# Two-layer metaformer on one core: half of delta and delta*u on GpSimd, earlier decay spreads, norm statistics on 128 columns, z projected before x

### Which function is being tuned?

```python
def _ln(x, w, b):
    mu = x.mean(-1, keepdims=True)
    var = x.var(-1, keepdims=True)
    return (x - mu) / jnp.sqrt(var + EPS) * w + b

def _mamba(xc, ...):                       # L = 4096 tokens, di = 64, N = 16
    xin, z = jnp.split(u @ in_proj_w.T, 2, axis=-1)
    xin = silu(causal_conv4(xin) + conv1d_b)
    dt, Bm, Cm = jnp.split(xin @ x_proj_w.T, [R, R + N], axis=-1)
    delta = jax.nn.softplus(dt @ dt_proj_w.T + dt_proj_b)
    A = -jnp.exp(A_log)
    dA = jnp.exp(delta[..., None] * A)
    dBu = delta[..., None] * Bm[:, :, None, :] * xin[..., None]
    h = dA_t * h + dBu_t                   # scan over the tokens
    y = einsum('bdn,bn->bd', h, C_t) + D_skip * xin
    return y * silu(z) @ out_proj_w.T
```

### Which lines change?

Norm: the gathered rows are now 4 groups of 4 rows, 128 columns wide (NJ = 4), so gather and spread are twice as many matmuls of half the width, and square root and reciprocal are half as wide. Projection: z's four quarters first, starting when two quarters of the normed input are there; dt's first two quarters wait only for the silus whose banks they use. Delta: quarters 0 and 1 stay on VectorE, 2 and 3 go to GpSimd, ahead of its work in the first chunk. The first B and C copies of pair 0 move from ScalarE to VectorE, ahead of delta. In pair 1, VectorE finishes the last y of pair 0 ahead of delta, not after it. TensorE spreads the first two decays' delta ahead of the first delta*u.

```diff
+NJ = 4
+HB = BANK // NJ
+GW = 32 + NJ - 1
...
-                for j in range(2):
+                for j in range(NJ):
+
+                    g = P + NJ - 1 - j
                     for k in (2 * (q % 2), 2 * (q % 2) + 1):
                         at = (k % 2) * BANK + j * HB
-                        mm = pe.matmul(PS[32 * k:32 * (k + 1), 4 * (q // 2), 0:HB], ones[:, P + 32 * j:P + 32 * (j + 1)],
-                                       ch(sq, q)[:, at:at + HB], start=(j == 0), stop=(j == 1))
+                        mm = pe.matmul(PS[32 * k:32 * (k + 1), 4 * (q // 2), 0:HB], ones[:, g:g + 32],
+                                       ch(sq, q)[:, at:at + HB], start=(j == 0), stop=(j == NJ - 1))
...
-                for j in range(2):
+                for j in range(NJ):
                     for k in range(4):
                         mm = pe.matmul(PS[:, 4 * h + k, j * HB:(j + 1) * HB],
...
-                    p, q = i % 2, i // 2
+
+                    p, q = i % 2, (i // 2 + NQ) % (2 * NQ)
...
-                        if first and p == 0:
-                            for i in range(4):
-                                bc_act(tk, par, i, BC_FIRST[i])
...
+                        for i in range(4):
+                            dve.wait_ge(bc_ps, t0 * 4 + (i + 1))
+                            dve.tensor_copy((BS, CS)[i // 2][:, 0, i % 2, :], PS[:, BC_FIRST[i], :]).then_inc(bc_copied, 1)
+                    if p:
+                        y_dve(t0 - 1, (NTC - 1) * TC, 1, 0)
+                    for q in range(2):
                         dve.wait_ge(dt_log, k + (q + 1))
                         if p == 0:
                             dve.wait_ge(dt_relu, n + (q + 1))
                         dve.tensor_tensor(ch(DEL, q), ch(DEL, q), ch(DU, q), ALU.add).then_inc(delta_ready, 1)
-                        if q:
-                            dve.wait_ge(delta_ready, k + q)
-                            dve.tensor_tensor(ch(DU, q - 1), ch(DEL, q - 1), ch(XIN[p], q - 1), ALU.mult).then_inc(du_ready, 1)
-                    dve.wait_ge(delta_ready, k + NQ)
-                    dve.tensor_tensor(ch(DU, NQ - 1), ch(DEL, NQ - 1), ch(XIN[p], NQ - 1), ALU.mult).then_inc(du_ready, 1)
-                    if p:
-                        y_dve(t0 - 1, (NTC - 1) * TC, 1, 0)
+                        dve.wait_ge(delta_ready, b * (NPAIR * 2) + (p * 2 + q + 1))
+                        dve.tensor_tensor(ch(DU, q), ch(DEL, q), ch(XIN[p], q), ALU.mult).then_inc(du_ready, 1)
...
+                    for q in range(2, NQ):
+                        pool.wait_ge(dt_log, b * (NPAIR * NQ) + (p * NQ + q + 1))
+                        if p == 0:
+                            pool.wait_ge(dt_relu, b * NQ + (q + 1))
+                        pool.tensor_tensor(ch(DEL, q), ch(DEL, q), ch(DU, q), ALU.add).then_inc(delta_pool, 1)
+                        pool.wait_ge(delta_pool, b * (NPAIR * 2) + (p * 2 + q - 1))
+                        pool.tensor_tensor(ch(DU, q), ch(DEL, q), ch(XIN[p], q), ALU.mult).then_inc(du_pool, 1)
...
-                pe.wait_ge(xnorm_ready, n + NQ)
-                for q in range(2 * NQ):
-                    if q >= 2:
-                        pe.wait_ge(silu_ready, b * (4 * NQ) + (2 * q - 2))
+                for step in range(2 * NQ):
+                    q = (step + NQ) % (2 * NQ)
+                    if step < 2:
+
+                        pe.wait_ge(xnorm_ready, n + 2 * (step + 1))
+                    if step >= 2:
+                        pe.wait_ge(silu_ready, b * (4 * NQ) + (2 * step - 2))
...
-                pe.wait_ge(silu_ready, b * (4 * NQ) + 4 * NQ)
                 for p in range(NPAIR):
                     if p == 0:
-                        project(w_dt[:, :], XIN[0], lambda q: None, dt_ready)
+
+                        project(w_dt[:, :], XIN[0], lambda q: pe.wait_ge(silu_ready, b * (4 * NQ) + (4 * NQ - 2 + q // 2 * 2)),
+                                dt_ready)
...
                     def chunk_pe(tk, c, par, first=False, last=False):
                         for k in range(NS // 2):
+                            if first and k == 0:
+
+                                if p:
+                                    pe.wait_ge(scanned, tk * NS - 2)
+                                for s in range(2):
+                                    spread(DEL, c, s, dA[s % 4], delta_spread)
+                                pe.wait_ge(du_ready, b * (NPAIR * 2) + (p * 2 + 1))
+                                for s in range(2):
+                                    spread(DU, 0, s, dU[s % 2], du_spread)
```

More of the change, by code:

```diff
@@ L30 @@
 BANK = 512
-HB = BANK // 2
+NJ = 4
+HB = BANK // NJ
+GW = 32 + NJ - 1
 DI, NS, R = 64, 16, 2
@@ L127, in build @@
         ident = sb(ctx, "ident", [P, P])
-        ones = sb(ctx, "ones", [P, 3 * P + 64])
+        ones = sb(ctx, "ones", [P, P + GW + NJ * P])
         seg_mask = sb(ctx, "seg_mask", [P, 4])
@@ L282, in build @@
         du_ready = sem("du_ready")
+        delta_pool = sem("delta_pool")
+        du_pool = sem("du_pool")
         bc_ps = sem("bc_ps")
@@ L423, in norm_pe @@
                 pe.wait_ge(s.rstd, n + 2 * (h + 1))
-                for j in range(2):
+                for j in range(NJ):
                     for k in range(4):
                         mm = pe.matmul(PS[:, 4 * h + k, j * HB:(j + 1) * HB],
-                                       ones[32 * k:32 * (k + 1), P + 64 + j * P:P + 64 + (j + 1) * P],
+                                       ones[32 * k:32 * (k + 1), P + GW + j * P:P + GW + (j + 1) * P],
                                        rows_of(sq, h)[32 * k:32 * (k + 1), :], start=True, stop=True)
@@ L980, in _ @@
                             dve.tensor_scalar(ch(DEL, q), pq(q), v("dt_b"), 0.0, ALU.add, ALU.max).then_inc(dt_relu, 1)
-                    for q in range(NQ):
+                        for i in range(4):
[4 more added lines that the diff above has]
+                    for q in range(2):
                         dve.wait_ge(dt_log, k + (q + 1))
@@ L1434, in chunk_pe @@
                                 pe.wait_ge(bc_copied, tk * 4 + 4)
-                            if k == 7 and c % 2 and not last:
-                                pe.wait_ge(du_ready, b * (NPAIR * NQ) + p * NQ + (c + 3) // 2)
+                            if k == 7 and c == 1:
+                                pe.wait_ge(du_ready, b * (NPAIR * 2) + (p * 2 + 2))
+                            elif k == 7 and c % 2 and not last:
+                                pe.wait_ge(du_pool, b * (NPAIR * 2) + (p * 2 + (c - 1) // 2))
                             for s in (2 * k, 2 * k + 1):
-                                spread(DEL, c, s, dA[s % 4], delta_spread)
+                                if not (first and k == 0):
+                                    spread(DEL, c, s, dA[s % 4], delta_spread)
                                 if s + 2 < NS:
@@ L1464, in _ @@
                     if p == 0:
-                        pe.wait_ge(dt_log, b * (NPAIR * NQ) + NQ)
+                        pe.wait_ge(dt_abs, b * (NQ + NTC) + NQ)
                         pe.wait_ge(dt_relu, n + NQ)
@@ L1468, in _ @@
                             spread_bc(0, i, BC_FIRST[i])
-                    pe.wait_ge(du_ready, b * (NPAIR * NQ) + p * NQ + 1)
-                    for s in range(2):
-                        spread(DU, 0, s, dU[s % 2], du_spread)
+                    pe.wait_ge(delta_ready, b * (NPAIR * 2) + (p * 2 + 1))
                     for c in range(NTC):
@@ L1787, in norm_tables @@
 def norm_tables():
-    gather, spread = np.zeros((P, 2, 32)), np.zeros((P, 2, P))
-    for j in range(2):
-        gather[:, j, j] = 1.0 / P
+    gather, spread = np.zeros((P, GW)), np.zeros((P, NJ, P))
+    gather[:, NJ - 1] = 1.0 / P
+    for j in range(NJ):
         spread[j::32, j, :] = 1.0
-    return np.concatenate([np.full((P, P), 1.0 / P), gather.reshape(P, 64), spread.reshape(P, 2 * P)], 1).astype(np.float32)
+    return np.concatenate([np.full((P, P), 1.0 / P), gather, spread.reshape(P, NJ * P)], 1).astype(np.float32)
 def spectrum_tables():
```

### Where does the old version spend its time?

How to read it: one execution, slowest core, us unless ns; L and a number is a source line. 1 busy time by engine, 2 the same in 40 slices (tenths; PEclk the granted TensorE clock), 3 DMA queues, 4 the chain that set the end, 5 groups by cost and what they waited for, 6 DMA issues and landing times.

```text
span 5061.4 us, 89487 instructions
## 1 busy us (share of the span) xinstructions
PE 4078.0 (81%) x31512; PEld 1978.7 (39%) x31512; DVE 3396.9 (67%) x3378; ACT 2314.1 (46%) x3171; POOL 1600.8 (32%) x1542
## 2 busy tenths in 40 slices
PE   3787888787787878878788499999999987866667
PEld 1311123211142211331112277777777757333343
DVE  3599986699975999659997354555545531678642
ACT  1466542665435656346654254555445530343420
POOL 0088950598802989108894000000000000000000
PEclk8999999899998999989999799999999995888889
DMA  5000001000010000100001622222222237000008
GB/s 143 0 1 1 1 34 34 1 1 1 34 34 1 1 1 1 68 0 1 1 1 34 260 85 91 91 95 84 93 89 97 87 136 141 9 1 1 1 18 315
DMA packets 163611, 264.10 MB, mean 52 GB/s; under 512 B 16608, under 2 KB 117088, under 8 KB 158496
## 3 DMA queue, kind: packets, MB, share of 16 engines
q1 hardware_dynamic: 163360, 260.93, 15.7%
HBM read 163.90 MB, written 96.99 MB: 52 GB/s over the span
## 4 chain that ended last, share of the span: by engine, by line
PE 61%; DVE 13%; issue 12%; ACT 7%; DMA 4%; SPq 2%; DVEq 1%; POOL 1%; ACTq 0%; POOLq 0%
PE PS L1414 9%; PE PS L1567 9%; PE PS L1585 9%; PE PS L1406 5%; PE PS L1421 5%; PE PS L410 4%; DVE XB L1030 3%; PE PS L1536 2%; PE PS L1390 2%; PE PS L1608 2%; ACT PS L730 2%; DVE HT L948 2%; PE PS L1357 2%; PE PS L1497 2%; PE PS L1521 1%
## 5 line engine op out<-in xcount | busy, mean ns | idle before, releaser
L1286 POOL TENSOR_TENSOR hc<-XB,CS 128x512 f32<-128x512 f32 x512 | 555.6, 1091 | 1077.7 <-DVE XB L1030 1069.1
L730 ACT ACTIVATE PS<-PS,a_neg 128x512 f32<-128x512 f32 x1024 | 633.6, 658 | 558.8 <-PE PS L1414 558.8
L1414 PE MATMUL PS<-DEL,sel 32*128 32x512 f32 x2048 | 612.5, 671 | 304.1 <-ACT dus L737 135.8
L785 ACT ACTIVATE G<-PS 128x1024 f32<-128x1024 f32 x544 | 558.9, 1080 | 238.2 <-PE PS L1567 232.5
L1414 PE MATMUL PS<-DU,sel 32*128 32x512 f32 x2048 | 616.3, 676 | 17.4 <-DVE DU L988 17.4
L1088 DVE COPY G<-PS 128x1024 f32<-128x1024 f32 x480 | 557.8, 1218 | 62.6 <-PE PS L1567 62.6
L1567 PE MATMUL PS<-VP,M 64*128 64x256 f32 x8192 | 575.9, 290 | 29.1 <-ACT YS L792 21.4
L1567 PEld LDWEIGHTS PS<-VP,M 64*128 64x128 f32 x8192 | 518.2, 185 | 111.7 <-issue 37.6
L1421 PE MATMUL PS<-hc,sel 128*32 128x512 f32 x2048 | 541.6, 612 | 16.8 <-POOL hc L1286 16.8
L1286 POOL TENSOR_TENSOR hc<-HT,CS 128x512 f32<-128x512 f32 x512 | 550.6, 1093 | 7.8 <-DVE HT L1030 4.6
L1414 PEld LDWEIGHTS PS<-DEL,sel 32*128 32x128 f32 x2048 | 166.3, 192 | 759.2 <-issue 532.9
(11 more groups left out here) (270 smaller groups left out, 6119.4 us busy)
## 6 DMA issues: line engine op xcount, KB each, us to landing
p_scratch<-PT SPq DMA_DIRECT2D x64, 512.0 KB, 2.9
PL<-p_scratch SPq DMA_DIRECT2D x32, 1024.0 KB, 5.0
uf_scratch<-SU SPq DMA_DIRECT2D x4, 4096.0 KB, 18.0
UW<-uf_scratch SPq DMA_DIRECT2D x128, 128.0 KB, 2.7
yf_scratch<-YS SPq DMA_DIRECT2D x64, 256.0 KB, 2.2
YL<-yf_scratch SPq DMA_DIRECT2D x8, 2048.0 KB, 23.1
UF<-in_weight_dram SPq DMA_DIRECT2D x14, 1024.0 KB, 14.2
UT<-in_weight_dram SPq DMA_DIRECT2D x12, 1024.0 KB, 14.5
```

Of the source, the lines that this page charges most:

```text
L730: act.activation(dA[s % 4], dA[s % 4], ACT.Exp, scale=a_neg[:, s:s + 1]).then_inc(da_ready, 1)
L785: act.activation(G[:, :, 4 * t:4 * t + 4, :].rearrange("p s e r -> p e s r"), PS[:, k:k + 2, :].rearrange("p a (h s r) -> p (a h) s r", h= ...
L1286: pool.tensor_tensor(hc[:, s % HD, :], hs[s], CS[:, par, seq(s), :], ALU.mult)\
L1414: pe.matmul(bank, spread_of[rows, s // 4, :], src[rows, c * TC:(c + 1) * TC], start=True, stop=True).then_inc(done, 1)
```

### How fast was the old version?

| | |
|---|---|
| median time | 5073.24 us |
| profiled execution | 5063.27 us, span 5061.4 us |
| TensorE / VectorE / ScalarE / GpSimd busy | 81% / 67% / 46% / 32% |
| granted TensorE clock, mean | 0.92 |
| a scan of 512 columns (VectorE) | 1.27 us, 16 a chunk |
| a product of 512 columns (VectorE) | 0.68 us, 10 a chunk |
| one half of a norm, 16 spread matmuls (TensorE) | 1.15 us |
| GpSimd, 512 columns | 1.09 us |

### What was expected?

The prediction took VectorE to bound the steady chunks, with gains outside them: delta 40, projection 12 and norms 8 us, 60 in sum. Less a little for a late GpSimd, 5073 - 58 = 5015 us, range 4997 to 5036.

### What happened to the run time?

Change in run time: -1.6%.

The kernel after takes 4991.04 us (median of 4 runs, 4988.12 to 4997.07) against 5075.95 us (4 runs, 5066.31 to 5079.98): a ratio of 0.9837, 95% interval 0.9822 to 0.9853, 84.9 us less. The profiled executions are 66 us apart, not 85: the one of before, at 5063 us, is faster than all four runs of it timed beside the kernel after. (The text above puts a batch element at some 500 us; the trace has 672.)

What follows compares the result with a forecast made beforehand.

Steps and rivals of the forecast that it cites:

- the step that failed most: Norms: halved reciprocals less doubled gather and spread matmuls, about 0.4 us a norm over 20 norms, 8 us.
- The delta term, 40 us: Ahead of eight first chunks: four of VectorE's eight operations go to GpSimd, 5.0 us saved each time, 40 us.
- The claim that GpSimd's time is hidden: Delta: GpSimd's four operations take 8.7 us and end at about 935 us, just when its first hc becomes due.
- up to 0.8 us: Delta: decays spread early and y taken ahead give up to this much more at each first chunk.
- The term was 3 us an element: Projection: z first and dt's first chunks under the last silus save 3 us, times 4, 12 us.
- z's tail: Projection before the change: 8.2 us of z bound by ScalarE after x, expected to go with z first.
- The strongest case that the prediction made for a slower kernel: Norms and delta: doubled matmuls cost 46 us, GpSimd's delays give 40 us back; about 5090 us, chance of slower 0.02.

### Why the gain was larger than predicted, and elsewhere

**The main cause of the 85 us is the norm.** Narrowing its rows from 256 to 128 columns, alone, took the kernel from 5073.6 to 5033.8 us, 39.8 us of the 84.9. Its chain from last square to first product is 1.14 us shorter in the norm looked at (4.80 to 3.66 us), and over all 28 norms it adds up to 158.4 us before and 128.2 us with this part alone: 30 us; the other 10 us of those 40 are in no instruction of the norm's chain. The prediction had 8 us for it, and this is the step that failed most: it priced 32 spread matmuls at 2.05 us "if issue bounds them", that is, by their number, and they take 1.17 us, no more than 16 of twice the width took (1.15 us). The same number of columns in twice as many matmuls cost nothing here. It also counted 20 norms where the profile has 28: the group it counted from was only one tile's, and layer 1 calls the same helper. In layer 1, from the load of its weights to the load of the experts', the kernel after and the one with the narrow norm alone both need 599 us, the profiled run of before 612 us.

**The delta term, 40 us, was not there.** The prediction gave GpSimd four of VectorE's eight operations and kept both engines at the durations that they show alone: 1.14 us and 2.2 us each. It had no term for the two beside each other. There they take 3.25 to 3.37 us and up to 3.32 us, so four of VectorE's own last 8.98 us where eight lasted 9.10. With GpSimd's half held back until VectorE had done its own, VectorE's took 1.22 us again and GpSimd's 2.35 us, which shows that the company is the cause. The Trainium skill, page "SBUF — State Buffer", section "Who interferes with whom", states that a VectorE instruction with two SBUF inputs contends with a GpSimd instruction that reads SBUF, and calls the port pair that they share an exclusive lock. By that rule the two take turns, and the trace agrees: in the kernel after, the ends of the operations, 907.7 us (GpSimd), 908.8 (VectorE), 911.0 (GpSimd), 912.1 (VectorE) and 914.3 (GpSimd), follow each other at 1.1 us where VectorE ends and 2.2 us where GpSimd ends, so that each lasts about 1.1 + 2.2 = 3.3 us. The products with one operand in PSUM kept their 0.68 us beside GpSimd, as the page's exception for a single SBUF input has it. The scans kept their time too, 2.45 us for two. What is left of the offload is 0.6 to 0.9 us a pair: put back on VectorE, the kernel took 5002.2 us, and by the traces about 4 of these 11 us are delta's. The delta part alone on the kernel before gained nothing: 5087.5 us against 5073.6.

**The claim that GpSimd's time is hidden held, for another reason than the one given.** Its four operations took 11.6 us, not 8.7; still, its first product with C came 0.8 us after it was free, when the first scan was done, and the fourth scan did not wait for GpSimd. But VectorE was not early either, so there was little to wait for; once VectorE was made early, the fourth scan waited 3.39 us. The stretch from first product to first scan fell from 4.30 to 4.05 us; whether that is the early spreading of the decays no run shows. The prediction had allowed up to 0.8 us.

**The projection had its size short, by a step it left out.** z's tail went and dt started under the last silus, as said: TensorE goes from x to dt without a gap. The term was 3 us an element and measured 5.0, so 20 us, not 12; alone this part brought 17.8 us. The prediction counted from TensorE's first matmul of the projection to the first Abs, and there its size came out: 42.1 us before (868.42 to 910.55), 39.4 after (849.92 to 889.28), 2.8 us less, though z stood 9.5 us ahead of x and not the 7.4 it had assumed, and x was 2.1 us shorter. The rest lies ahead of that first matmul: it now waits for two quarters of the normed input and not for four, and starts 2.4 us after ScalarE begins to write them (847.50 to 849.92), where it was 4.8 us (863.64 to 868.42). The sum had nothing for this. The clock did not help in the balance. x took 29.82 us before, behind 3.75 us of idleness and with a granted clock of 0.54 in its first 4.6 us, close to the lower of the two levels (1.2 and 2.4 GHz); it takes 27.76 us at 1.00 now. But z now stands first, behind 2.85 us of idleness, and its 32 matmuls begin at a granted clock of 0.62 and take 9.43 us, where they took 7.69 us (1.88, 3.82 and 1.99) behind x: of the 2.1 us that x gained, z lost 1.7. The section "HAM oscillation — how this bites in real kernels" of the page "TensorE: Matmul & The Clock Gate" in the Trainium skill describes TensorE falling to the lower level in waits between bursts; these rows agree.

**The clock as a term of its own was left out.** The norm alone, the projection alone and delta alone change the time by -39.8, -17.8 and +13.9 us, which sums to -44; the whole change brought -85. The 41 us between (some 16 us more or less, an estimate from the intervals of the four measurements) cannot be the parts' own durations, which are the same in the single runs as in the whole. By the traces much of them sits in stretches that the part made alone does not touch, and that run at one level of the clock in one kernel and at the other in the next. From the last scan of an element to the sum after its fourth norm (x1), over the four elements, the kernel before needs 139.6 us; the three parts alone change that by -2.2, +6.7 and +14.6 us, +19 together, and the whole change by +3. In one element the granted clock there was 0.77 with delta alone and 0.92 before. The norm after the convolution, in the element shown, ran at a mean granted clock of 0.83 before and 1.00 after.

In layer 1 one group of 256 matmuls shows how much one such place can weigh. First the kernel with the projection alone, then the kernel after (groups of TensorE, that stage):

```profile
L1718 PE MATMUL PS<-PT,UT 128*128 128x64 f32 x256 | 39.9, 337 | 1.6 <-DVE PT L1228 1.6
```

```profile
L1740 PE MATMUL PS<-PT,UT 128*128 128x64 f32 x256 | 29.0, 275 | 1.6 <-DVE PT L1232 1.6
```

That is 11 us for the same instructions: the granted clock of the first 128 was 0.55 in the one, 1.00 in the profiled run of before. The group took 39.9 us also with delta alone and with the convolution's bank computed twice; 29.0 us in the profiled runs of the kernel before, of the norm alone, of the kernel after and of its two variants (delta all by VectorE, GpSimd's half held back). So it is no part of the 66 us between the profiled runs of before and after. It may be part of the 85 all the same: the profiled run of before, 5063 us, is one of its fastest, and the times of the four kernels with wide norm rows spread over 16 to 26 us (7 to 31 runs each), those of the four with narrow rows over at most 9.3 us (four runs each). If the slower runs of before have this group at the lower level, it is also the 10 us that the norm alone gained beyond its chain. Only one run of each kernel was traced, so this is not shown.

The change was thus favoured in some places by where its gaps fell, and not in others (from the last scan to the first addition of the output 8.73 us before, 10.79 after), in part by accident: the length of a gap does not decide alone (before the same sixteen matmuls, 3.02 us of idleness was followed by the lower clock, 3.26 us was not). What does decide was not settled. Filling one such gap with 2.6 us of matmuls kept the clock up there and moved the fall elsewhere, with no change in time (5073.2 against 5072.3 us).

**The ledger.** Norm 31, projection 20, delta about 2: 53 of the 85 us are in the durations of what was changed. Of the 32 others, 13 lie between the two profiled runs, in stretches as named, and 19 between these runs and the medians, where no trace can say. They are read as the clock, but not added up to the whole.

The strongest case that the prediction made for a slower kernel, doubled matmuls at their full price and a GpSimd late at the fourth scan, did not occur in either half.

### What carries over to other kernels?

Before work goes from VectorE to GpSimd, look at where both engines' operands lie: two inputs in SBUF on one side and an SBUF reader on the other took turns here, and splitting such work between them gained next to nothing (8.98 us against 9.10 us). Beside VectorE's PSUM-reading work GpSimd's share ran undisturbed, but started later, and most of the gain went again in a wait for GpSimd. Price narrower matmuls by the columns that they move as well as by their number, and look for a row of each kind. Count a helper's calls over every tile that it serves, not from one group of the page. And where TensorE idles for some microseconds at a time, a change of schedule moves the clock in stretches that it doesn't touch, by tens of microseconds here: single parts need not sum, and a gain of that size is not yet a property of the edit.

### What was not expected of the hardware?

- VectorE's 1024-column operation on two SBUF operands went from 1.22 to 3.37 us beside GpSimd, more than two and a half times; the 512-column product with a PSUM operand stayed at 0.68 us.
- Thirty-two matmuls of 32 rows and 128 columns took 1.17 us, sixteen of 256 columns 1.15 us; the gather likewise 1.07 and 1.06 us.
- A reciprocal of 128 columns took 0.95 us, of 256 columns 1.72 us.
- With 3.0 us and 3.3 us of idleness ahead, the same sixteen matmuls took 10.12 us in one kernel and 7.15 us in the other.
- The same 128 matmuls of layer 1 took 14.5 us at a granted clock of 1.00 in one kernel and 25.4 us at 0.55 in another, with the same code for all of that layer.
